# A ring of 28 gathered edge tiles with 14 arrival semaphores in the place of 24 with 8, with tables for unordered edges and shared buffers

**Profiler page.** One profiled execution on the slowest core, in us unless ns is written; L12 is line 12 of the kernel. 1 busy time (PEld: TensorE's weight loads), 2 busy tenths in 40 slices (PEclk: granted clock), 3 DMA queues, 4 the chain that ended last, 5 costly groups with the idle time before them and its releaser, 6 DMA issues.

```text
span 3691.4 us, 66265 instructions
## 1 busy us (share of the span) xinstructions
PE 2881.6 (78%) x12188; PEld 2225.7 (60%) x12189; DVE 2281.4 (62%) x5210; ACT 1706.7 (46%) x3193; POOL 2171.0 (59%) x2212
## 2 busy tenths in 40 slices
PE   0477766777777778787887878878888689999997
PEld 0356645555555556556666666666666567777775
DVE  6456545555555556566676766667777556666665
ACT  4344434444444434344454544445455355555554
POOL 0656555666655655376666766666676155666665
PEclk9877767888778888887888888888888799999998
DMA  7667666767766565476666666666676365455543
GB/s 287 205 194 220 208 194 204 219 213 215 234 205 190 166 173 167 162 206 205 179 193 194 208 187 186 194 191 199 192 212 187 101 171 130 93 107 126 125 78 66
DMA packets 234510, 663.13 MB, mean 180 GB/s; under 512 B 46538, under 2 KB 48132, under 8 KB 227292
## 3 DMA queue, kind: packets, MB, share of 16 engines
q0 software_dynamic: 151392, 464.53, 47.0%
q10 hardware_dynamic: 60768, 127.43, 9.6%
q1 hardware_dynamic: 22300, 70.69, 5.3%
HBM read 550.67 MB, written 111.83 MB: 179 GB/s over the span
## 4 chain that ended last, share of the span: by engine, by line
PE 52%; issue 12%; another core or an unknown queue 10%; DVE 8%; DMA 5%; ACTq 3%; POOL 3%; ACT 3%; DVEq 2%; SPq 1%; POOLq 0%
PE ps L1561 24%; PE ps L1588 11%; PE ps L1589 9%; DVE r_lo L1185 4%; POOL rows L671 3%; ACT r_hi L804 2%; PE ps L1657 1%; DMA rows<-h_scratch,srcT 1%; DMA m_g<-gate_scratch,idx_g 1%; PE ps L1608 1%; PE ps L1689 1%; PE ps L1701 1%; ACTq L365 1%; DMA ln_in<-in_x 1%
## 5 line engine op out<-in xcount | busy, mean ns | idle before, releaser
L804 ACT ACTIVATE r_hi<-rows 128x512 fp32r x1680 | 989.1, 624 | 839.4 <-issue 342.4
L1185 DVE TENSOR_TENSOR r_lo<-rows,r_hi 128x512 fp32r<-128x512 f32 x1680 | 1125.4, 686 | 218.9 <-ACT r_hi L804 171.1
L671 POOL DMA_INDIRECT rows<-xn_scratch,srcT x782 | 839.9, 1074 | 568.4 <-SPq L572 343.4
L671 POOL DMA_INDIRECT rows<-h_scratch,srcT x782 | 870.9, 1114 | 464.7 <-issue 214.1
L1588 PE MATMUL ps<-r_hi,sel 128*128 128x512 f32 x1680 | 876.9, 522 | 219.5 <-DVE r_lo L1185 158.0
L1589 PE MATMUL ps<-r_lo,sel 128*128 128x512 f32 x1680 | 748.7, 446 | 0.0
L1588 PEld LDWEIGHTS ps<-r_hi,sel 128*128 128x128 f32 x1680 | 373.4, 222 | 348.2 <-DVE r_lo L1185 189.5
L1177 DVE TENSOR_TENSOR sel<-iota_g,dstT 128x384 fp32r (+4 forms) x602 | 317.8, 528 | 414.3 <-PE ps L1589 195.3
L1587 PEld LDWEIGHTS ps<-ones_col,sel 128*128 128x128 f32 x840 | 188.4, 224 | 486.5 <-issue 252.7
L1587 PE MATMUL ps<-ones_col,sel 128*128 128x2 f32 x840 | 176.9, 211 | 381.2 <-DVE r_lo L1185 250.3
L1561 PE MATMUL ps<-wts,sT 128*128 128x512 f32 x1176 | 428.4, 481 | 0.0
(11 more groups left out here) (262 smaller groups left out, 3271.5 us busy)
## 6 DMA issues: line engine op xcount, KB each, us to landing
expert_weights_scratch<-w_both ACTq DMA_DIRECT2D x64, 512.0 KB
wts<-expert_weights_scratch SPq DMA_DIRECT2D x32, 1024.0 KB
w_raw<-in_L_ffn_W ACTq DMA_DIRECT2D x64, 256.0 KB
self_t<-xn_scratch ACTq DMA_DIRECT2D x49, 256.0 KB
h_scratch<-x_t ACTq DMA_DIRECT2D x49, 256.0 KB
self_t<-h_scratch ACTq DMA_DIRECT2D x49, 256.0 KB
w_raw<-in_x ACTq DMA_DIRECT2D x49, 256.0 KB
out<-x_t ACTq DMA_DIRECT2D x49, 256.0 KB
```

Source lines behind the costliest of these rows:

```text
L671: pool.indirect_dma_start(rows[:, t % SLOTS, :], None, rows_d, bass.IndirectOffsetOnAxis(ap=srcT[:, t:t + 1], axis=0)).then_inc(s_rows[t % ...
L804: act.activation(r_hi[:, ring(k), :], slot_of(t), ACT.Copy) \
L1185: dve.tensor_tensor(r_lo[:, ring(k), :], slot_of(t), r_hi[:, ring(k), :].bitcast(F32), ALU.subtract).then_inc(S["lo"] if k < ST else S["lo ...
```

**Old kernel.**

| what | value |
|---|---|
| time, median of 3 runs (lowest to highest) | 3753.87 us (3705.65 to 3770.65) |
| the profiled execution's own time | 3693.18 us |
| its span, first to last instruction | 3691.4 us |
| busy: PE / DVE / ACT / POOL | 2881.6 / 2281.4 / 1706.7 / 2171.0 us |
| mean granted TensorE clock, of full speed | 0.848 |
| chain that ended last: PE / issue / another core or an unknown queue | 52% / 12% / 10% of the span |
| the same chain: DVE / DMA / ACTq / POOL | 8% / 5% / 3% / 3% |

**Reference program.**

```python
def _sage_layer(h, src, dst, W_self, W_neigh, b, n_nodes):
    agg = segment_sum(h[src], dst, n_nodes)              # h: [6250, 512], edges: 100000
    deg = segment_sum(ones, dst, n_nodes)
    return relu(h @ W_self + agg / max(deg, 1)[:, None] @ W_neigh + b)

h = layernorm(x)
h = _sage_layer(_sage_layer(h, ..., W_self1, W_neigh1, b1), ..., W_self2, W_neigh2, b2)
x = x + h
xf = layernorm(x)
topv, topi = top_k(xf @ Wg, 2)                           # 8 experts
y_e = layernorm(relu(xf @ W1[e] + b1[e]) @ W2[e] + b2[e]) * gamma[e] + beta[e]
out = x + sum over the two chosen experts of softmax(topv) * y_e
```

**Change tried.** The ring has 28 slots and 14 arrival semaphores. SyncE's blocks are then 28 arrivals long, and the release of four slots is a step of its own. GpSimd loops over 784 tiles in place of 782, and the first gathers wait for earlier arrivals in other places. Tables are added: one tells whether the edges are in such an order that consecutive groups share at most 12 tiles (`loose` is 0 then, and all goes as before); if not, every group passes through all tiles, and the ring is filled once per group ("lap"). ScalarE reads one cell more per group (`tab_pos`), SyncE works out the lap by a division at each release. The ring, the raw weights, the LayerNorm buffers of the start and the tiles of the expert stage lie in one block of SBUF, so the gather of tile 24 in layer 1 waits until the raw weights have been used.

```diff
-SLOTS = 24
-FLY = 8
+SLOTS = 28
+FLY = 14
+BLOCKS = ET // SLOTS
+PER_LAP = ET // BATCH
+SHARED = 12
...
-        w_raw = sb("w_raw", [P, 2, KC, D])
+        store_all = sb("store_all", [P, 32, D])
+        rows, w_raw = store_all[:, 0:SLOTS], store_all[:, 24:32].rearrange("p (m k) n -> p m k n", m=2)
+        raw_blocks = store_all[:, SLOTS:SLOTS + 2]
...
-            m_x = sbc(c3, "m_x", [P, D])
+            m_x, m_h, m_yb, m_n, m_ng, m_y = (store_all[:, i] for i in range(6))
...
         def layer(...):
             def tile(g, more={}):
                 packed = value(eng, cell(table, g), ET * PACK + ET)
                 t0, n = within(packed // PACK, ET), within(packed % PACK, ET)
+                if places:
+                    t0 = value(eng, cell(places, g), NT * ET)
...
-            def arrived(l, i, j):
-                S, t = L[l], i * SLOTS + j
-                sp.wait_ge(s_rows[j % FLY], landed(l, i, j))
+            def arrived(l, before, b, j):
+                S = L[l]
+                sp.wait_ge(s_rows[j % FLY], before + b * (16 * SLOTS // FLY) + 16 * (j // FLY + 1))
                 sp.sem_inc(S["arr"], 1)
-                if isinstance(t, int) and t < LAG:
-                    return
-                if (j - LAG) % BATCH == 0:
-                    m = (t - LAG) // BATCH if isinstance(t, int) else i * (SLOTS // BATCH) + (j - LAG) // BATCH
-                    packed = value(sp, ...tab_need[m]...)
-                    sp.wait_ge(S["lo"], packed // PACK)
-                    sp.wait_ge(S["lox"], packed % PACK + 1)
-                    sp.sem_inc(S["slot"], BATCH)
+            def freed(l, b, j):
+                S = L[l]
+                m = within(b * (SLOTS // BATCH) + (j - LAG) // BATCH, NT * PER_LAP)
+                at, lap = (m, 0) if isinstance(m, int) else (within(m % PER_LAP, PER_LAP - 1), within(m // PER_LAP, NT - 1))
+                packed = value(sp, ...tab_need[at]...)
+                sp.wait_ge(S["lo"], packed // PACK + lap * ST)
+                sp.wait_ge(S["lox"], packed % PACK + lap * (ET - ST) + 1)
+                sp.sem_inc(S["slot"], BATCH)
...
-                for t in range(TT):
-                    if t >= SLOTS and t % BATCH == 0:
-                        pool.wait_ge(S["slot"], t - SLOTS + BATCH)
-                    elif t >= FLY and t % BATCH == 0:
-                        pool.wait_ge(S["arr"], t - FLY + BATCH)
-                    pool.indirect_dma_start(rows[:, t % SLOTS, :], None, rows_d, ...)
+                for t in range(ET):
+                    if l == 0 and t == 24:
+                        pool.wait_ge(s_wset, 2)
+                    if t >= SLOTS and t % BATCH == 0:
+                        pool.wait_ge(S["slot"], t - SLOTS + BATCH)
+                    elif t >= FLY - BATCH and t % BATCH == 0:
+                        pool.wait_ge(S["arr"], t - FLY + BATCH)
+                    gather(t)
+                with pool.If_lt(pool.to_reg(1), pool.to_reg(laps)):
+                    with pool.Fori(1, laps) as lap:
+                        for t in range(ET):
+                            if t % BATCH == 0:
+                                alone(pool, S["slot"], lap * ET + (t - SLOTS + BATCH))
+                            gather(t)
...
-                layer(act, half, hooks, tab_tile, loop_end=loop_end,
+                layer(act, half, hooks, tab_tile, places=tab_pos, loop_end=loop_end,
...
+            def in_order():
+                # late: does a group's end lie more than SHARED tiles behind the next group's first tile
...
-                if c == 4:
+                if c == 3:
+                    in_order()
+                if c == 5:
                     tables2()
-                if c == 7:
+                if c == 8:
                     tables3()
```

More of the change, by code:

```diff
@@ L51 @@
 TT = -(-E // P)
-SLOTS = 24
-FLY = 8
+SLOTS = 28
+FLY = 14
 BATCH = 4
+BLOCKS = ET // SLOTS
+PER_LAP = ET // BATCH
+SHARED = 12
+assert ET % SLOTS == 0 and SLOTS % FLY == 0 and SLOTS % BATCH == 0
 LAG = ST + BATCH - 1
+assert LAG % BATCH == 0 and SLOTS > LAG + BATCH
 SELW = 3
@@ L120, in build @@
         tab_extra = sb("tab_extra", [1, NT + 1], I32)
+        tab_pos = sb("tab_pos", [1, NT], I32)
+        tab_laps = sb("tab_laps", [1, 2], I32)
         tab_tiles = sb("tab_tiles", [1, NE + 1], I32)
@@ L149, in build @@
         with ExitStack() as c1:
-            ln_in = [sbc(c1, f"ln_in{i}", [P, LN_ROWS, D]) for i in range(LN_BUF)]
-            ln_out = [sbc(c1, f"ln_out{i}", [P, LN_ROWS, D]) for i in range(LN_BUF)]
+            ln_in = [store_all[:, i * LN_ROWS:(i + 1) * LN_ROWS] for i in range(LN_BUF)]
+            ln_out = [store_all[:, (LN_BUF + i) * LN_ROWS:(LN_BUF + i + 1) * LN_ROWS] if i < 2 else
+                      sbc(c1, f"ln_out{i}", [P, LN_ROWS, D])[:] for i in range(LN_BUF)]
             ln_bst = [sbc(c1, f"ln_bst{i}", [P, LN_ROWS, 6]) for i in range(2)]
@@ L168, in build @@
             cmp_v = sbc(c1, "cmp_v", [EP, NT, EB])
-            first_c = sbc(c1, "first_c", [EP, NT])
+            first_c = sbc(c1, "first_c", [EP, NT + 1])
             end_c = sbc(c1, "end_c", [EP, NT])
@@ L172, in build @@
             end_g = sbc(c1, "end_g", [NT, 1])
+            next_g = sbc(c1, "next_g", [NT, 1])
+            late = sbc(c1, "late", [NT, 1])
+            loose = sbc(c1, "loose", [P, 1])
+            tight = sbc(c1, "tight", [NT, 1])
+            lap_row = sbc(c1, "lap_row", [1, NT])
+            in_lap = sbc(c1, "in_lap", [EP, NT])
             span_g = sbc(c1, "span_g", [NT, 1])
@@ L196, in build @@
         with ExitStack() as c2:
-            rows = sbc(c2, "rows", [P, SLOTS, D])
             r_hi = sbc(c2, "r_hi", [P, RING, D], F32R)
@@ L206, in build @@
             h_t = x2_t
-            x_t, xn2_t = w_raw[:, 0, 1], w_raw[:, 0, 2]
+            x_t, xn2_t = w_raw[:, 1, 0], w_raw[:, 1, 1]
             w_both = sbc(c2, "w_both", [P, 2, 2, D], F32R)
@@ L214, in build @@
             oh_r = [oh_flat[:, NE * P + 2 * COLS:NE * P + 2 * COLS + P], oh_r1[:]]
-            xT = w_raw[:, 1, 1].rearrange("p (k n) -> p k n", k=KC)
+            xT = w_raw[:, 1, 2].rearrange("p (k n) -> p k n", k=KC)
             deg_m = sbc(c2, "deg_m", [P, 1])
@@ L355, in build @@
         SPARE = 6
-        TAB_DONE = 36
-        NEED_DONE = 34
+        TAB_DONE = 52
+        NEED_DONE = 50
         EXPERT = 16 * (KC + 3)
@@ L386, in ln_part @@
         def ln_part(t, c):
-            return t[:] if c < LN_CH - 1 else t[0:LN_LEFT, 0:1]
+            return t[:, :] if c < LN_CH - 1 else t[0:LN_LEFT, 0:1]
         def ln_rows(c):
@@ L420, in within, with layer @@
             return v if isinstance(v, int) else v.with_bounds(min_val=0, max_val=top)
-        def layer(eng, step, hooks, table, opening=None, tail=None, loop_end=None, early=None, lead=0, last=0):
+        def layer(eng, step, hooks, table, places=None, opening=None, tail=None, loop_end=None, early=None, lead=0, last=0):
             back = max([d for fs in hooks.values() for _, d in fs] + [2 if early else 0])
@@ L448, in tile @@
                     with eng.Fori(0, n) as j:
-                        step(ST, g, x0 + j, within(t0 + ST + j, ETP - 1))
+                        step(ST, g, x0 + j, within(t0 + ST + j, (NT if places else 1) * ETP - 1))
                     if loop_end:
@@ L486, in slot_of @@
             return rows[:, bass.ds(t % SLOTS, 1), :].rearrange("p a d -> p (a d)")
-        def landed(l, i, j):
-            return i * (16 * SLOTS // FLY) + 16 * (j // FLY + 1 + l * len(range(j % FLY, TT, FLY)))
         def rows_at(t, n):
@@ L557, in load_rows_of @@
                     sp.dma_start(gbb[:, par, i], at(d).to_broadcast([P, D])).then_inc(s_expert[par], 16)
-            def arrived(l, i, j):
-                S, t = L[l], i * SLOTS + j
-                sp.wait_ge(s_rows[j % FLY], landed(l, i, j))
+            def arrived(l, before, b, j):
+                S = L[l]
+                sp.wait_ge(s_rows[j % FLY], before + b * (16 * SLOTS // FLY) + 16 * (j // FLY + 1))
                 sp.sem_inc(S["arr"], 1)
-                if isinstance(t, int) and t < LAG:
-                    return
-                if (j - LAG) % BATCH == 0:
-                    m = (t - LAG) // BATCH if isinstance(t, int) else i * (SLOTS // BATCH) + (j - LAG) // BATCH
-                    packed = value(sp, tab_need[0:1, m:m + 1] if isinstance(m, int) else
-                                   tab_need[0:1, bass.ds(within(m, ET // BATCH - 1), 1)], NT * (ST + 1) * PACK)
-                    sp.wait_ge(S["lo"], packed // PACK)
-                    sp.wait_ge(S["lox"], packed % PACK + 1)
-                    sp.sem_inc(S["slot"], BATCH)
+            def freed(l, b, j):
+                S = L[l]
+                m = within(b * (SLOTS // BATCH) + (j - LAG) // BATCH, NT * PER_LAP)
+                at, lap = (m, 0) if isinstance(m, int) else (within(m % PER_LAP, PER_LAP - 1), within(m // PER_LAP, NT - 1))
```

(79 more changed lines are left out.)

17 lines of the change are left out of this document (6 added, 11 removed).

**Predicted.** In the layers tiles were taken to be mostly supplied faster than used, so supply was not the bound. Sum: -30 (ring) + 40 (read) + 5 = +15 us on 3753.87, about 3768 us, range 3670 to 3850 us.

**Outcome.** The kernel now needs 3.5% more time.

The changed kernel is slower: a median of 3864.22 us (3848.82 to 3886.62, ten runs) beside 3749.79 us for ten runs of the kernel before, a ratio of 1.0351 with a 95% interval of 1.0302 to 1.04. The executions of one kernel spread by some 2%, so each ratio in this document compares the faster executions of both kernels and is not the quotient of the two medians beside it, which are of all executions. The two profiled executions lie further apart than the medians (3884.0 and 3691.4 us); the traces say where time went, the medians say how much.

A forecast was written before the change was run, and what follows sets the result against it.

The forecast's parts named there:

- the ring: Graph layers: four more slots and more gathers in flight recover part of ScalarE's 84.5 us wait for arrivals; gain 30 us.
- The last clause: Graph layers: after running four tiles further ahead once, GpSimd is held by the same releases at the same moments.
- the rival that the forecast named for its slow side: Deeper gathers could delay ScalarE's other transfers, about 3870 us; slower by over 2% had chance 0.20.
- The read: Head of each group on ScalarE: one more table cell read, half of 98 on the path at about 0.8 us, 40 us.
- The price of 0.8 us: Assumed cost of each added ScalarE table read on the path; such reads took 1.25 and 0.28 us on the chain.
- The expert stage: Stage outside the two graph layers: it keeps its work, as the change acts on the layers only.
- The tables, the division and the shared buffers: Table steps beside the first LayerNorm: a few microseconds; SyncE's division: once per four tiles, SyncE running ahead; shared buffers not mentioned.
- the fast rival: Layers: ScalarE's arrival and unexplained waits are gathers held by 8 semaphores; 14 remove them, about 3660 us; over 2% faster: 0.16.

**Why the change made the kernel slower, and where the forecast failed.**

**The cause.** The kernel is slower because its ring gives slots out earlier, so that GpSimd gathers further ahead, and because ScalarE reads one cell more per group. Each cost time by itself. The ring of 28 with 14 semaphores, put alone into the kernel before, took 3756.76 us beside 3665.56: +2.9% (1.3 to 4.4). ScalarE's second table read per group, put alone into it, took 3700.14 us: +1.9% (0.3 to 3.5). All that remains of the change when both are undone (shared buffers, tables, divisions, 28 slots with releases at the old pace) took 0.9906 of the kernel before. The product, 1.0289 x 1.0188 x 0.9906 = 1.038, agrees with the 1.034 and 1.035 measured, within wide intervals. These overlap, so which of the two is larger is not settled. Nor do they add up evenly: taking the read from the changed kernel left 1.0274, taking the early release from it left 1.0175, and only both together brought the time back.

**Not the slots but the moment of release.** The forecast put the ring at a gain of 30 us: four more tiles once, more gathers in flight, and after that the same releases at the same moments. The last clause is the step that failed. The ring changed what the releases wait for. SyncE's waits for landing rows fell from 574.2 to 55.9 us of the stretch from 300 to 2700 us, those for VectorE rose from 347.0 to 1203.4 us: slots were given out as soon as they had been read, no longer at the pace at which gathers land. That the moment does it, not the 28 slots, is shown by the kernel with 28 slots in which releases again belong to arrivals that are on their way: SyncE's waits were back to 675.4 us for rows and 350.6 us for VectorE, and with the read gone as well the time was 0.9906, against 1.0274 with the early release. (That kernel has 7 semaphores in place of 14 too, but after the first fill only the releases hold GpSimd.) Measured, the ring alone was worth +106 us (0.0289 x 3665.56), not -30.

**Why tiles that come earlier make the kernel slower.** The waits for rows were not what held it: they fell from 84.5 to 31.9 us on ScalarE while the kernel lost 3.5%. Three things bear on what did.
- It isn't the gathers' traffic in the main. With only 32 of 128 rows fetched per tile, 365 in place of 663 MB, the kernel before became slower by 3.9% (3.1 to 4.7), and with the ring of 28 by 5.6%. Both are against the rival that the forecast named for its slow side, gathers that hold up ScalarE's other transfers: its time, 3870 us, was close to the 3864.22 measured, but its mechanism would have made these two kernels faster.
- The early release in the code need not be slow. The ring of 28 with it and without the second read took 1.0274 of the kernel before. The same kernel with a small write and a wait ahead of each of GpSimd's gathers, which puts neighbours 1.45 us apart in the median where they had been 1.26, took 0.9391 (3503.74 beside 3743.48 us), 8.6% less (0.9391 / 1.0274 = 0.914). GpSimd then waited only 28.4 us for slots, and releases went by landing rows again.
- What shrank is the time in which TensorE does nothing by its records: 841.9 to 633.0 us, with the same 2880 to 2884 us of busy time; in the measured change it had grown from 809.8 to 968.1 us (909.7 in a second trace). The time in the layers in which TensorE, VectorE and ScalarE all stand still goes the same way: 299 us before, 397 and 356 changed, 323 without the second read, 155 paced.

So spacing the gathers out gave back more than the ring had cost: that is measured. How it comes about is read from the traces, and there the signals by which TensorE tells the others that a matmul is done stand out. Paired in order with the matmuls that send them (300 to 2700 us), they come on average 2.3 us after the modelled ends in the kernel before, 2.6 in the changed one, 2.2 in that one without the read and 1.0 in the paced kernel; those of ScalarE and VectorE come 0.05 us after theirs or less in all four. The late ones belong to GpSimd's bursts. Where GpSimd was issuing gathers back to back when the matmul ended, its signal came 2.7 us late in the kernel before and 3.2 us in the changed one; elsewhere 0.5 and 0.2 us. And they come in a bunch when GpSimd stops: at the 46 places of the kernel before where it issues no gather for over 4 us, TensorE's signals come at less than 0.9 a us in the 4 us before the end of the last gather, and at 4.3 a us from 1.5 to 2.0 us after it (65 places and 5.7 a us in the changed kernel). In the expert stage of the kernel before (2950 to 3450 us), with TensorE busy for 93% of the time, they came 0.01 us after.

One group's end in the kernel before shows it. GpSimd issued 16 gathers in a row from 781.06 us on; the last ended at 802.34. ScalarE stood idle for 10.67 us ahead of the copy of a group's transposes at 804.35 us, although these are recorded as early as here:

```profile
790.52 0.60 PE L1601 MATMUL ps<-ident,self_t 128*128 128x128 f32 x4
```

Their signal came at 804.33 us, and those of four later sums and a dense product followed within 0.28 us. These are recorded between 791 and 797 us, and one sum alone takes 0.39 us or more, so these signals were late, and not the matmuls alone. From 797 us on all three engines stood still. A ring that releases early makes the bursts longer: gathers with gaps under 0.8 us come 9.0 to 10.1 in a row on average in the four kernels with releases at the old pace and full gathers, and 11.1 to 13.6 in the four traces with the early release. The small write in the paced kernel puts a gap of 0.49 us ahead of a gather in place of 0.31 us. That longer bursts hold TensorE's signals up, and that the gaps let them through, fits these figures, but no run changes the gaps alone, and whether issuing the gathers or their transfers hold the signals up can't be told. Nor does it settle why quarter gathers are slower: the three engines stood still for longer there (382 us with 24 slots, 469 with 28), but the average delay of the signals, 2.2 and 2.5 us, is about that of full gathers. Where the 0.9% of the remaining parts comes from is open too.

**The clock goes along, but isn't the size of it.** From 500 to 1300 us the granted clock, a mix of the records' two levels 1.2 and 2.4 GHz, was 0.80 in the kernel before, 0.77 in the changed one, 0.78 in the same without the read and 0.84 in that kernel paced. With quarter gathers it was 0.81 in a kernel that is 3.9% slower. TensorE's busy time differs by 34 us between the first two and by 4 us between the paced kernel and the same one unpaced, against 192.6 and 205 us of span. The Trainium skill, "TensorE: Matmul & The Clock Gate", section "HAM oscillation — how this bites in real kernels", has it that matmuls in bursts with waits between them fall back to the low clock again and again. The direction agrees, 0.84 paced and 0.78 unpaced; but most of the loss here lies in idle time.

**The read was foreseen, and its size is not settled.** The forecast had ScalarE often start a group, so that a second read stands in the path, at half of 98 reads of 0.8 us: 40 us. Alone it cost about 69 us (0.0188 x 3665.56; interval 11 to 126, which holds the 40). That it costs is seen in ScalarE's wait before the rounding of tiles too: 348.5 to 387.4 us in the four traces with the second read, 273.4 to 324.0 us in the seven without. The price of 0.8 us came from two reads of 1.25 and 0.28 us, the longer of which fetched the place of an extra tile, not of a group's first. At one group's head of the changed kernel the first read and what follows it took 1.74 us, from 852.88 to 854.62, and the second 1.06 us, from there to 855.68, but such places are not the rule: the 98 second reads took 42.0 us in all, 0.43 us on average and 0.28 in the median. With the 0.26 us that followed the read there, 98 come to some 67 us. So each costs less than was put down, and if the 69 us hold, nearly all lie on the path in place of half. The Trainium skill, "Runtime: NRT & Kernel Launch", section "Instruction fetch mechanics", gives about 200 ns for each register loaded. The reads here are of a table in SBUF and took 0.28 us in the median and up to 1.43 us, so the measurement decides.

**What held.** The expert stage kept its time: 185.3 of the 192.6 us between the spans lie before the last group is closed. The tables, the division and the shared buffers cost nothing that can be measured, as the 0.9906 shows. And the fast rival, gathers held by eight semaphores, did not hold: the waits for rows fell to 31.9 us, and the time rose.

**What to carry to other kernels.**

Before a ring is made deeper, look at what each release waits for, not only at how long the producer waits: a few more slots can turn "released when the next rows land" into "released when the last rows are read", and that changes the pace of the whole pipeline. Where the producer waits for slots and the consumers hardly wait for rows, more depth had nothing to give here; try the opposite, gathers spaced out a little (here 6.1% faster than the kernel before). Where an engine stands still although the matmul that it waits for is long recorded, look at what GpSimd is doing meanwhile. Count every register read at the head of a round, once per round, on the engine that starts the round, at its mean over the whole trace and not at the length of one that stands on the chain.

**What the runs showed of the hardware that was not expected.**

- Slowing the engine that issues the gathers, with 0.22 us of writing and a wait for its own signal before each, made the program 6.1% faster (3503.74 beside 3743.48 us).
- Fetching a quarter of the rows made it 3.9% slower (3822.88 beside 3696.17 us), with a DMA share of 0.32 in place of 0.67.
- While GpSimd issued gathers back to back, TensorE's signals came on average 2.7 us after the modelled ends of its matmuls (kernel before) and 3.2 us (changed kernel), elsewhere in the layers 0.5 and 0.2 us. They bunched 1.5 to 2.0 us after the last gather of a burst had ended. ScalarE's and VectorE's signals came 0.03 us after theirs or less.
- A read of one table cell into a register on ScalarE took 0.28 us in the median and up to 1.43 us (98 second reads of the changed kernel, 42.0 us in all).
